# VectorE work of the third layer moved or fused, its tail fused, and the tail's sums of squares made by ScalarE

## The diff under test

The stage order of phases 2 and 3 is changed. The tail's affine goes from GpSimd (four passes) to VectorE (two passes of a fused operation). Its sum of squares goes from VectorE to ScalarE (`Square` with `accum_out`). The square of the relu goes from VectorE to ScalarE. In phase 3, and for the normalisations for it made at the end of phase 2, the last step of `ln` is made by ScalarE. The mix is one operation for each tile instead of two: `keep` holds mu - 1, `diff` has x itself at the first token of a sequence, and x + (mu - 1) * diff is computed. In the last part of phase 2 the tail's later steps come at slot 17 at the latest and the output product two slots earlier.

```diff
-RANK = {"xt": -1, "tail": 2, "affine": 10, "ss": 1, "mt": 1.1, "kv": 1.2, "q": 1.3, "qk": 1.3, "vp": 1.5, "kt": 1.4, "av": 1.6,
-        "wol": 1.15, "to": 1.7, "xa": 1.8, "ts": 1.8, "ot": 1.8, "wo": 1.9, "oqt": 0.5, "woq": 1.95, "bo": 0, "cm": 9}
-
-TAIL = (14, 14, 15, 18, 18, 18, 19, 19, 20)
-AFFINE, OUTPUT = (14, 14, 15, 15, 16, 16, 17, 17), 21
+RANK = {"xt": -1, "tail": 2, "affine": 2, "cm": 1.05, "ss": 1, "mt": 1.1, "kv": 1.2, "q": 1.3, "qk": 1.3, "vp": 1.5, "kt": 1.4, "av": 1.6,
+        "wol": 1.15, "to": 1.7, "xa": 1.8, "ts": 1.8, "ot": 1.8, "wo": 1.9, "oqt": 0.5, "woq": 1.95, "bo": 0}
+
+TAIL = [(14, ("tail", 0)), (14, ("tail", 1)), (14, ("affine", 0, 0)), (15, ("affine", 0, 1)), (15, ("tail", 2)),
+        (15, ("affine", 1, 0)), (16, ("affine", 1, 1)), (16, ("tail", 3)), (17, ("tail", 4)), (17, ("tail", 5)),
+        (18, ("tail", 6)), (19, ("tail", 7)), (20, ("tail", 8))]
+OUTPUT = 21
 
 
 def attention(phase, part, following):
@@ -133,13 +135,12 @@
             at(2 * b + 7, "ot", b)
             at(2 * b + (7 if b == GB - 1 else 8), "wo" if b == GB - 1 else "wol", b)
     if phase == 2:
-        for k, slot in enumerate(TAIL):
-            at(slot, "tail", k)
-        for k, slot in enumerate(AFFINE):
-            at(slot, "affine", k // 2, k % 2)
-        at(OUTPUT, "oqt")
-        at(OUTPUT, "woq", 0)
-        at(OUTPUT, "woq", 1)
+        for slot, stage in TAIL:
+            at(17 if part == "last" and slot > 17 else slot, *stage)
+        output = OUTPUT - 2 if part == "last" else OUTPUT
+        at(output, "oqt")
+        at(output, "woq", 0)
+        at(output, "woq", 1)
     else:
         at(-2, "xt", 0)
         at(-2, "xt", 1)
@@ -163,7 +164,7 @@
         turn = turned(following) if following < 8 else []
         if phase == 2:
             before = {}
-            ahead = {0: turn, 1: [("diff",), ("ln", 0, 1), ("ln", 1, 1)], 3: [("mix",), ("ln", 2, 1)]}
+            ahead = {0: turn, 1: [("diff",), ("ln", 0, 1), ("ln", 1, 1)], 4: [("mix",), ("ln", 2, 1)]}
             ahead = ahead if turn else {}
         else:
             ahead = {4: turn[:]}
@@ -298,16 +299,17 @@
         more = part != "last"
         ln = [("ln", 0), ("ln", 1), ("ln", 2)]
         tail = [("tail", k, 0) for k in range(9)]
-        affine = [("affine", k, half, 0) for k in range(4) for half in range(2)]
+        first, second = ([("affine", k, half, 0) for half in range(2)] for k in range(2))
+        front_, back = turned(3) + [("kact",)], [("r", 0), ("r", 1), ("diff",)]
         if part == "first":
 
-            return (tail[0:2] + [("k", 0), ("k", 1)] + turned(3) + tail[2:3] + [("diff",)] + affine
-                    + [("r", 0), ("r", 1), ("kact",), ("mix",)] + ln + [("vv", 0), ("vv", 1)])
+            return (tail[0:2] + first + [("k", 0), ("k", 1)] + front_ + back + ln[0:2] + tail[2:3] + [("mix",)] + ln[2:3]
+                    + second + tail[3:4] + [("vv", 0), ("vv", 1)] + tail[4:9])
         if part == "second":
-            return ([("k", 0), ("k", 1)] + turned(3) + [("diff",)] + tail[3:9] + [("r", 0), ("r", 1), ("kact",), ("mix",)]
-                    + [("vv", 0), ("vv", 1), ("oqt", 0), ("woq", 0, 0), ("woq", 1, 0)] + ln)
+            return ([("k", 0), ("k", 1)] + front_ + back + [("mix",), ("oqt", 0), ("woq", 0, 0), ("woq", 1, 0)] + ln[0:2]
+                    + [("vv", 0), ("vv", 1)] + ln[2:3])
         return ([("ln", 0), ("ln", 1)] * more + [("k", 0), ("k", 1)] + turned(3) * more + [("diff",)] * more
-                + [("r", 0), ("r", 1), ("kact",)] + [("ln", 2)] * more + [("mix",)] * more + [("vv", 0), ("vv", 1)])
+                + [("kact",), ("r", 0), ("r", 1)] + [("ln", 2)] * more + [("mix",)] * more + [("vv", 0), ("vv", 1)])
 
     turn, lg, ln = turned(following)[0:2], [("lg",)], [("ln", k) for k in range(3)]
     gates, split = gate(following), [("split",)] * (following != 5)
@@ -619,6 +621,7 @@
         lane_bit = sb("lane_bit", [P, 1], I32)
         parity = sb("parity", [P, 2])
         bkm = sb("bkm", [P, KT, 2])
+        keep = sb("keep", [P, 2, KT])
         keymask = sb("keymask", [P, GT], BF16)
         lane5 = sb("lane5", [P, 2], I32)
         pickf = sb("pickf", [P, 4], F32)
@@ -708,9 +711,8 @@
         coef_ready = sem("coef_ready")
         diff_ready = sem("diff_ready")
         qs_ready = sem("qs_ready")
-        shift_ready, xn_made = sem("shift_ready"), sem("xn_made")
-        tail_mean, tail_read = sem("tail_mean"), sem("tail_read")
-        tail_rstd, tail_affine = sem("tail_rstd"), sem("tail_affine")
+        affine_made, squares_made = sem("affine_made"), sem("squares_made")
+        shift_ready, xn_made, shift3_ready = sem("shift_ready"), sem("xn_made"), sem("shift3_ready")
         side_ready, side_read = sem("side_ready"), sem("side_read")
         gate_ready, coef_out = sem("gate_ready"), sem("coef_out")
         spread_in, spread_read = [sem("spread_in0"), sem("spread_in1")], sem("spread_read")
@@ -742,6 +744,10 @@
         def sequence(st, b, n):
 
             return ((ATT[st.phase] - 1) * NG + st.i + n) * GB + b
+
+        def on_act(st, at):
+
+            return st.phase == 3 or st.phase == 2 and len(at) > 1
 
         def both(st):
 
@@ -1027,32 +1033,13 @@
 
                         v = lambda z: z[:, :, :].rearrange("p k (b n) -> p (k b) n", b=GB)
                         pool.wait_ge(a_done, st.a("xt", 1, 1) + 1)
+                        pool.tensor_copy(v(diff)[:, :, 0:1], v(xnT)[:, :, 0:1])
                         pool.tensor_tensor(v(diff)[:, :, 1:P], v(xnT)[:, :, 1:P], v(xnT)[:, :, 0:P - 1], ALU.subtract
                                            ).then_inc(diff_ready, 1)
                     elif stage == "exs":
                         add_aside(st, stage, at, side, scaled_out, side_ready)
                     elif stage == "qx":
                         pool_quantise(st, at)
-                    elif stage == "affine":
-
-                        k, half, n = at
-                        two = slice(2 * half, 2 * half + 2)
-                        o2, shape = o_norm[:, two], [P, 2, D]
-                        pool.drain()
-                        if k == 0:
-                            pool.wait_ge(tail_mean, st.tailed(n) + 1)
-                            pool.tensor_tensor(o2, o_tok[:, two], mvt[:, two, 0:1].to_broadcast(shape), ALU.subtract
-                                               ).then_inc(tail_read, 1)
-                        elif k == 1:
-                            if half == 0:
-                                pool.wait_ge(w_in["rows"], 16 * 4)
-                            pool.tensor_tensor(o2, o2, rows[:, 0].unsqueeze(1).to_broadcast(shape), ALU.mult)
-                        elif k == 2:
-                            pool.wait_ge(tail_rstd, st.tailed(n) + 1)
-                            pool.tensor_tensor(o2, o2, rstdt[:, two].unsqueeze(2).to_broadcast(shape), ALU.mult)
-                        else:
-                            pool.tensor_tensor(o2, o2, rows[:, 1].unsqueeze(1).to_broadcast(shape), ALU.add
-                                               ).then_inc(tail_affine, 1)
                     elif stage == "bo":
 
                         pool.wait_ge(xn_ready, st.normalised() - 1)
@@ -1583,6 +1570,20 @@
                                                          scale=parity[:, e:e + 1], bias=bkm[:, f, e:e + 1])
                             else:
                                 ins = act.activation(kTm[:, :, e, seq], two(o), fn, scale=parity[:, e:e + 1])
+                    elif stage == "ln" and at[0] == 2 and on_act(st, at):
+
+                        act.wait_ge(shift3_ready, 1 if ph == 2 else st.i + 2)
+                        group = at[1] if len(at) > 1 else st.normed
+                        for b in range(GB):
+                            ins = act.activation(xn[:, b, :], x[:, group, b, :], ACT.Identity,
+                                                 scale=rstd[:, b:b + 1], bias=shift[:, b:b + 1])
+                        ins.then_inc(xn_ready, 1)
+                    elif stage == "tail" and at[0] == 3:
+
+                        act.wait_ge(affine_made, 2 * (st.tailed(at[1]) + 1))
+                        for b in range(GB):
+                            ins = act.activation(junk[:, b, :], o_norm[:, b, :], ACT.Square, accum_out=qst[:, b:b + 1])
+                        ins.then_inc(squares_made, 1)
                     elif stage == "xs":
 
                         act.wait_ge(shift_ready, st.i + 2)
@@ -1675,6 +1676,9 @@
                         ins = act.activation(silu[:, at[0] % 2, :], bank[:, :], ACT.Silu)
                     elif stage == "k":
                         ins = act.activation(krelu[:, at[0], :], bank[:, :], ACT.Relu)
+                    elif stage == "kact":
+                        act.drain()
+                        act.activation(kact[:, :, :], krelu[:, :, :], ACT.Square).then_inc(kact_ready, 1)
                     elif stage == "r":
                         half, = at
```

(50 more changed lines are left out.)

## What the kernel has to compute

```python
# bit_linear(x, w): RMS norm, 8-bit rounding per token, ternary weights
out = attention(bit_linear(layernorm(x), wq), bit_linear(ctx, wk), bit_linear(ctx, wv))   # 16 heads of 16
mu, var = mean(out), mean(square(out - mu))
out = (out - mu) * rsqrt(var + LN_EPS) * ln_gamma + ln_beta
x = x + tanh(g_xattn[1]) * bit_linear(out, wo)        # this normalise-and-quantise is the "tail"

xn = layernorm(x)
x_prev = concatenate([zeros, xn[:, :-1, :]], axis=1)
xr = mu_r * xn + (1.0 - mu_r) * x_prev
xk = mu_k * xn + (1.0 - mu_k) * x_prev
r = sigmoid(xr @ W_r.T)
k_act = square(relu(xk @ W_k.T))
x = x + tanh(g_ffn[1]) * r * (k_act @ W_v.T)
```

## The kernel as it stood

| | |
|---|---|
| time, median of 3 runs | 1413.12 us (1408.39 to 1414.34) |
| the profiled execution, time and span | 1415.0 us, 1413.2 us |
| TensorE busy | 1266.3 us (90%) |
| VectorE busy | 872.7 us (62%) |
| ScalarE busy | 572.2 us (40%) |
| GpSimd busy | 465.2 us (33%) |
| mean granted clock of TensorE | 0.938 |

### One profiled run, no edit

The page is one execution under the profiler, slowest core; times in us unless marked ns, Lnnn a source line. Parts: engine busy times, 40 slices in busy tenths (PEclk is TensorE's granted clock), DMA queues, the critical chain, the costliest instruction groups (busy, mean ns, idle before and its releaser), DMA issues.

```text
span 1413.2 us, 28839 instructions
## 1 busy us (share of the span) xinstructions
PE 1266.3 (90%) x11554; PEld 1075.0 (76%) x11554; DVE 872.7 (62%) x2092; ACT 572.2 (40%) x1063; POOL 465.2 (33%) x539
## 2 busy tenths in 40 slices
PE   5999999998989999998876666689998889998998
PEld 4888888876778888887655554468887778877998
DVE  5876575764775655655576776855664455554664
ACT  3544444344443333322564432125552165653332
POOL 4534443335543233234253444201110041110333
PEclk9999999999999999999696867799997999998999
DMA  6010000003302111121300000000000000000000
GB/s 231 2 61 1 16 1 2 1 31 128 119 32 80 55 69 53 63 73 44 145 2 1 1 2 1 1 1 17 32 17 1 1 17 17 17 2 1 16 16 31
DMA packets 21797, 49.49 MB, mean 35 GB/s; under 512 B 4824, under 2 KB 11744, under 8 KB 20896
## 3 DMA queue, kind: packets, MB, share of 16 engines
q1 hardware_dynamic: 21664, 47.64, 9.6%
HBM read 45.40 MB, written 2.23 MB: 34 GB/s over the span
## 4 chain that ended last, share of the span: by engine, by line
PE 65%; issue 11%; DVE 10%; ACT 4%; POOL 3%; POOLq 3%; DVEq 3%; DMA 1%; SPq 0%; ACTq 0%
PE d_bank L1083 13%; PE a_bank L1083 10%; PE s_pair L1083 7%; PE t_pair L1083 5%; PE t_pair L1266 4%; PE s_pair L1396 3%; PE s_pair L1258 3%; PE t_pair L1396 3%; PE a_bank L1312 2%; PE t_pair L1343 2%; PE s_pair L1343 2%; PE d_bank L1222 1%; PE a_bank L1297 1%; POOLq L1041 1%; PE a_bank L1285 1%
## 5 line engine op out<-in xcount | busy, mean ns | idle before, releaser
L1960 DVE TENSOR_REDUCE cmxs<-s_pair 128x8 f32<-128x1024 f32 x96 | 117.2, 1221 | 76.7 <-PE s_pair L1258 75.8
L1266 PE MATMUL t_pair<-work_q,work_k 32*128 32x128 f32 x1536 | 150.5, 314 | 0.0
L1258 PE MATMUL s_pair<-work_k,work_q 32*128 32x256 f32 x768 | 116.8, 424 | 27.8 <-DVE cmxs L1960 10.6
L1266 PEld LDWEIGHTS t_pair<-work_q,work_k 32*128 32x128 f32 x1536 | 126.3, 202 | 2.0
L956 POOL TENSOR_TENSOR work_k_r<-work_k,work_k_r 128x512 fp32r<-128x512 f32 x56 | 72.2, 1290 | 157.7 <-ACT work_k_r L1673 157.7
L1258 PEld LDWEIGHTS s_pair<-work_k,work_q 32*128 32x128 f32 x768 | 76.0, 201 | 43.1 <-DVE cmxs L1960 21.4
L1673 ACT ACTIVATE work_k_r<-work_k 128x512 fp32r<-128x512 f32 x56 | 35.4, 632 | 144.5 <-DVE work_k L2075 135.8
L994 POOL TENSOR_TENSOR head_out_r<-head_out,w_ffn_r 128x512 fp32r<-128x512 f32 x32 | 41.3, 1289 | 151.8 <-ACT head_out L1617 151.8
L1263 PE MATMUL t_pair<-c_hi 12*128 12x128 bf16 x768 | 88.6, 227 | 1.4 <-ACT c_hi L1596 1.2
L936 POOL TENSOR_TENSOR rstds<-nv,minus_half 128x4 f32<-128x4 f32 x31 | 33.8, 1090 | 153.0 <-DVE nv L1859 152.9
L1019 POOL TENSOR_TENSOR c_hi<-cmxs,ones 128x16 bf16<-128x16 f32 x48 | 10.8, 225 | 214.7 <-DVE cmxs L1960 214.7
(11 more groups left out here) (597 smaller groups left out, 4102.1 us busy)
## 6 DMA issues: line engine op xcount, KB each, us to landing
x_hi<-coef_rows SPq DMA_DIRECT2D x16, 512.0 KB, 3.6
c_hi<-coef_rows SPq DMA_DIRECT2D x16, 512.0 KB, 3.6
ctxT<-in_ctxT SPq DMA_DIRECT2D x10, 512.0 KB, 3.4
w_ffn<-in_w SPq DMA_DIRECT2D x3, 1024.0 KB, 6.5
w_ffn<-in_w SPq DMA_DIRECT2D x1, 2304.0 KB, 9.1
work_v<-in_ctx SPq DMA_DIRECT2D x4, 512.0 KB, 3.8
w_ffn<-in_we SPq DMA_DIRECT2D x1, 2048.0 KB
out<-x SPq DMA_DIRECT2D x4, 512.0 KB, 3.2
```

What stands on the lines that cost most here:

```text
L1258: mm_s = pe.matmul(s_pair[:, e, f * 256:(f + 1) * 256].rearrange("p (e k) -> p e k", e=2), qT[strip(r), f, seq], kTm[strip(r), f, :, seq], ...
L1266: mm_t = pe.matmul(t_pair[:, e, m * P:(m + 1) * P], kTm[strip(r), f, m % 2, seq_t], qT[strip(r), f, seq_t], start=False, stop=True)
L1960: dve.tensor_reduce(cmxs[:, j // 2 % 2, 2 * (j % 2):2 * (j % 2) + 2, :], s_pair[:, :, :].rearrange("p e (m k) -> p e m k", m=4), AX.X, ALU.max
```

## Forecast, written ahead of the run

TensorE was taken to idle because VectorE is late, four waits adding to 29 us. Gains of 8 (tail), about 13 (other three waits) and about 3 (edges, scheduling, cold stretches) make 24 us off 1413: 1389 us, range 1376 to 1404.

## Timing with the edit

The kernel now needs 1.5% less time.

The changed kernel takes 1389.59 us (median of 4 runs, 1387.84 to 1395.34) against 1412.84 us before (1408.39 to 1414.34): ratio 0.9848, 95% interval 0.9811 to 0.9884. The profiled execution took 1388.96 us, its span 1387.0 us.

What follows compares the result with a forecast made beforehand.

Steps and rivals of the forecast that it cites:

- TensorE's 12.1 us wait for the quantised tail: Third attention layer: TensorE's wait for the last group but one's tail falls from 12.1 to about 4 us, 8 gained.
- the waits in the FFN (8.9, 4.5 and 3.5 us): Token-mix FFN: TensorE's waits for the relu's square, mixed inputs and normalised x; about 13 us gained together.
- The term that was short: Third attention and FFN: shorter edges, per-group scheduling and fewer cold stretches of TensorE give about 3 us more.
- The quiet GpSimd: VectorE's small operations shorten without GpSimd's affine beside them: one mix edge operation took 1.23 us beside it, 0.23 us without.
- The pass of 2.68 us: Tail's affine on GpSimd: the two multiplications by gamma, called half of the affine, took 2.68 us.
- The way to the slower side: Affine's 3.3 us a group delays scores, squares delay ScalarE's score copies, FFN wait moves to read-out: about 1418 us; slower 0.04.
- The reordering: FFN: mix ahead of the tail's long chain, tail's end behind the read-out; counted within the waits' gain of about 13 us.

## Looking back

### Why the prediction was right in time and range, and short in one term

**Main cause.** The largest part of the gain comes from taking the tail's affine, four passes a group, off GpSimd, together with an order of stages that can use it. Measured from the start of the third attention to the end of the FFN behind it, the kernel took 270.9 us before and 242.4 after. With the affine and the sums of squares put back and everything else as changed it took 262.7 us (1405.38 us in all, against 1389.59), so 20.3 of the 28.5 us hang on those two, and the squares alone account for at most 6.9 of them. With the order changed and no operation moved it took 270.1 us (1415.66 in all, no gain); with the operations moved in the old order 255.9 (1406.02 in all). Neither half reaches the whole. In the new order, with the affine on GpSimd, VectorE stands still for 27.1 us, against 6.6 before: 14.6 us until GpSimd's first pass has read the attention's output, and 12.5 us at the sums of squares. Part of the 14.6 is how the passes were placed in that kernel, two at each place; another placement was not tried.

TensorE's idle time shows it more evenly than the whole, because its busy time moved by several us even where nothing was changed (it includes waits of single matmuls and depends on the granted clock):

| kernel | third attention and FFN | TensorE idle | TensorE busy | granted clock |
|---|---|---|---|---|
| before | 270.9 us | 78.5 | 192.3 | 0.79 |
| new order, no operation moved | 270.1 | 71.6 | 198.6 | 0.79 |
| operations moved, old order | 255.9 | 71.0 | 184.9 | 0.82 |
| changed, affine and squares back | 262.7 | 70.8 | 191.9 | 0.79 |
| changed, GpSimd passes that nobody reads | 255.9 | 67.4 | 188.5 | 0.81 |
| changed, squares back | 249.3 | 57.9 | 191.5 | 0.79 |
| changed, mix with its edge operations | 247.5 | 57.3 | 190.2 | 0.81 |
| changed | 242.4 | 56.6 | 185.7 | 0.82 |

The two parts gained differently. In the attention the affine decides: with it and the squares back on GpSimd and VectorE the attention takes 200.6 us, more than the 194.6 before, against 183.8 changed. In the FFN 14.1 of the 17.7 us stay with both back (62.1 us, against 76.2 before and 58.6 changed), so these come from the order there and from the other moved work.

**GpSimd costs in two ways.** One is the chain: VectorE waits for passes it needs. The other is the load: when GpSimd made the same passes on data that nobody read, beside VectorE's own affine, the stretch was 13.5 us longer, and VectorE was busy 179.4 us instead of 162.6 with the same 434 instructions. A single affine operation grew from 0.48 to at most 1.48 us, a mix operation from 0.75 to 1.77, each beside a pass of 1.26 us that had begun just before it. How much each would cost by itself in the old kernel wasn't separated: while VectorE waits for a pass, it isn't slowed by it. The reductions of the scores, which read TensorE's output memory, kept their 1.2 us.

The Trainium skill's page "SBUF — State Buffer", section "Who interferes with whom", says that a VectorE instruction with two inputs in SBUF contends with a GpSimd instruction that reads SBUF, and that the ports the two share are an exclusive lock. By that rule the trace agrees: the affine operation of 1.48 us began 0.06 us after the start of such a pass and ended 0.28 us after its end, and the reductions, with no input in SBUF, are untouched.

**Step by step.**

- The forecast was 1389 us, 1376 to 1404; it is 1389.59. That it is so near is partly luck: third attention and FFN together gained 28.5 us where 24 were forecast, and 4.3 us were given back in unchanged code behind them, which began at a granted clock of 0.67 against 1.00.
- TensorE's 12.1 us wait for the quantised tail was to fall to 4, 8 us gained. It fell to 2.0, with 3.1 us of a new wait for the copy behind it. The attention as a whole gained 10.8 us, 8.7 of them as idle time of TensorE. Right in kind and about in size.
- Of the waits in the FFN (8.9, 4.5 and 3.5 us) 13 were to be gained. All three all but vanished, one of 4.3 us came in their place (the last group's tail product, now inside the second step), and the FFN gained 17.7 us: 13.1 as idle time of TensorE, as forecast, and 4.5 as busy time of the same 200 matmuls, 55.6 to 51.1 us at a granted clock of 0.84 and then 0.90.
- The term that was short is the last one: about 3 us for shorter edge operations, the order within a group and fewer stretches of TensorE at a low clock. Idle time fell by 21.9 us where the waits were to give 21, and busy time by 6.6 us.
- The quiet GpSimd was seen only as shorter small operations. It is more than that: its passes also lengthen VectorE's wide operations, and the load alone was measured at 13.5 us, 10.8 of them as idle time of TensorE. It is not a term beside the waits; it is part of why they were long. The edges are real but small: with them back and GpSimd quiet the kernel took 1393.34 us, ratio 0.9854 against 0.9848, and an edge operation 0.23 us. The pass of 2.68 us that the prediction called half of the affine was one of its four, a quarter.
- The way to the slower side was that the affine's 3.3 us a group would delay the score maxima, and ScalarE's squares its work on the scores. Both happened on a small scale: the affine took 3.5 us in three groups and 4.6 in one, TensorE's wait for the maxima grew from 10.3 to 12.8 us, and once it waited 3.9 us for exponentials that stood behind the squares on ScalarE. But VectorE was rid of more than that by the operations it gave away and by the waits and slowings from GpSimd: its busy time in the attention fell from 129.5 to 123.2 us.
- The reordering was forecast as a gain by itself (the mix ahead of the tail's chain). It gains 5.8 us in the FFN by itself, and 5.0 are lost in the attention, where TensorE's idle time is no longer than before (56.6 against 57.9 us) but its busy time is. In the whole time its worth appears only with the moved operations: the FFN takes 76.2 us before, 70.5 with the order, 70.1 with the operations, and 58.6 with both.

What stays open: how much of the FFN's gain belongs to the square of the relu and how much to the last step of the normalisation, which weren't undone one by one. Together with the mix they took the FFN from 70.5 to 62.1 us with the affine still on GpSimd. Open too is the share of the squares: with them alone back on VectorE the kernel took 1396.1 us, and between 1 and 7 us of the part measured here are theirs.

### What to carry to other kernels

Elementwise passes on GpSimd are not free because GpSimd is idle: here four passes a group cost 13.5 us over four groups, most of it through VectorE, even when nobody used their result. Where VectorE is late and GpSimd works beside it, look first at what a fused operation on VectorE would take: here eight of 0.44 us replaced four passes, and the kernel was faster. What is handed to ScalarE is not free either, if it waits there ahead of work that TensorE needs. And judge an order and a placement together: the order alone gained nothing in time here, as it made VectorE wait longer for GpSimd.

### What the runs showed that was not expected

- With passes on GpSimd that no one waits for, almost the whole gain was gone (ratio 0.9987 against 0.9848). 13.5 us of that lie where the passes run, for the most part by slower VectorE operations; the rest lies elsewhere and is not shown to be their doing.
- Unchanged pieces of the program vary by several us with the granted clock: one between two attentions took 73.3 to 83.7 us in eight traces, and in one kernel 30 us at the end of the last attention were granted 0.62, against 0.93 in the changed kernel, and the rest of the program took 9.6 us longer. With differences of this size a landmark-to-landmark time in the trace says more of a local change than the whole.
